# Value products on 64 columns of the array in turn, score products all on 128 rows, key and value biases as a 97th row

**Profiler page.** One profiled execution on the slowest core, in us unless ns is written; L12 is line 12 of the kernel. 1 busy time (PEld: TensorE's weight loads), 2 busy tenths in 40 slices (PEclk: granted clock), 3 DMA queues, 4 the chain that ended last, 5 costly groups with the idle time before them and its releaser, 6 DMA issues.

```text
span 376.1 us, 7356 instructions
## 1 busy us (share of the span) xinstructions
PE 343.0 (91%) x2341; PEld 310.0 (82%) x2341; DVE 216.5 (58%) x488; ACT 224.9 (60%) x505; POOL 213.4 (57%) x291
## 2 busy tenths in 40 slices
PE   7895769979999999999999995999999999999990
PEld 6573658757987888878899884999999999999990
DVE  5667878757966854667663791233343544435440
ACT  3638896734886764767876382455465564645640
POOL 9397979762674684831635178543364545645452
PEclk9999878998999999999999998799999999999996
DMA  7868684993352412103051031031132102221020
GB/s 198 263 165 240 146 204 93 245 201 69 77 118 62 84 44 76 19 4 121 2 185 39 0 114 56 0 108 41 53 84 84 56 28 73 58 67 56 28 84 28
DMA packets 42936, 34.51 MB, mean 92 GB/s; under 512 B 19371, under 2 KB 40398, under 8 KB 42910
## 3 DMA queue, kind: packets, MB, share of 16 engines
q1 hardware_dynamic: 39210, 26.35, 27.3%
q0 software_dynamic: 2864, 7.17, 6.0%
q10 hardware_dynamic: 835, 0.67, 0.7%
HBM read 22.35 MB, written 12.35 MB: 92 GB/s over the span
## 4 chain that ended last, share of the span: by engine, by line
PE 62%; POOL 9%; ACT 8%; issue 7%; DVE 5%; DMA 4%; SPq 2%; POOLq 1%; ACTq 0%; DVEq 0%
PE y_ps L1427 24%; PE h_ps L1427 15%; PE s_ps L1427 9%; PE bank L1427 8%; PE bank L1560 3%; DMA v_rows<-v 2%; SPq L520 2%; POOL hT_lo L692 2%; POOL sorted_dram L683 2%; DMA stage<-in_ctx 2%; ACT xn L942 1%; PE bank L1659 1%; ACT xn L860 1%; POOL probs L664 1%; ACT probs L912 1%
## 5 line engine op out<-in xcount | busy, mean ns | idle before, releaser
L1393 DVE TENSOR_TENSOR hT_lo<-h,hT_hi 128x256 fp32r<-128x256 f32 x72 | 31.8, 442 | 46.4 <-ACT h L1048 41.0
L664 POOL TENSOR_TENSOR probs<-probs,rinv 128x616 f32<-128x616 f32 x32 | 41.0, 1282 | 28.0 <-DVE rinv L1218 27.0
L1045 ACT ACTIVATE hT_hi<-h_ps,vec_cols 128x256 fp32r<-128x256 f32 x36 | 17.1, 476 | 45.6 <-PE h_ps L1427 41.3
L1427 PE MATMUL y_ps<-sw_hi,hT_hi 128*128 128x256 f32 x128 | 38.8, 303 | 3.9 <-POOL hT_lo L692 3.9
L1427 PE MATMUL y_ps<-ew_hi,hT_hi 128*128 128x256 f32 x144 | 41.6, 289 | 0.0
L1427 PE MATMUL y_ps<-ew_hi,hT_lo 128*128 128x256 f32 x144 | 40.3, 280 | 0.0
L1427 PE MATMUL y_ps<-ew_lo,hT_hi 128*128 128x256 f32 x144 | 40.3, 280 | 0.0
L692 POOL TENSOR_TENSOR hT_lo<-h,hT_hi 128x512 fp32r<-128x512 f32 (+1 forms) x25 | 26.8, 1074 | 23.4 <-ACT h L965 23.0
L960 ACT ACTIVATE hT_hi<-h_ps,vec_cols 128x512 fp32r<-128x512 f32 (+1 forms) x40 | 24.2, 604 | 23.1 <-PE h_ps L1427 22.7
L1427 PE MATMUL bank<-pT,v_diag 128*128 128x256 f32 (+1 forms) x160 | 36.5, 383 | 0.5 <-ACT pT L921 0.5
L793 POOL DMA_INDIRECT out<-final,scatter_token x18 | 19.4, 1076 | 30.7 <-DVE final L1412 16.1
(11 more groups left out here) (197 smaller groups left out, 1093.7 us busy)
## 6 DMA issues: line engine op xcount, KB each, us to landing
stage<-in_L_ffn_w SPq DMA_DIRECT2D x4, 1024.0 KB, 5.8
v_diag<-v_rows SPq DMA_DIRECT2D x8, 512.0 KB
sorted_dram<-empty_rows SPq DMA_DIRECT2D x10, 257.0 KB, 9.0
xs<-sorted_dram SPq DMA_DIRECT2D x10, 257.0 KB
stage<-in_L_ffn_sw SPq DMA_DIRECT2D x2, 1024.0 KB, 6.7
x_all<-in_x SPq DMA_DIRECT2D x1, 1536.0 KB, 11.4
part_dram<-x_all SPq DMA_DIRECT2D x3, 512.0 KB
k_dram<-probs SPq DMA_DIRECT2D x8, 154.0 KB, 2.6
```

The lines of the kernel that those rows point to most:

```text
L664: nc.gpsimd.tensor_tensor(pq, pq, rinv[:, b % 2, k, :].unsqueeze(2).to_broadcast([P, HG, KEYS]), ALU.mult).then_inc(p_ready, 1)
L1045: nc.scalar.activation(hT[0][:, c % HB, 0:RTOK], hidden_bank(c % 4)[:, 0:RTOK], ACT.Relu, bias=b1_sb[:, 1 + e, c:c + 1]).then_inc(h_hi, 1)
L1393: nc.vector.tensor_tensor(hT[1][:, c % HB, 0:RTOK], h32[:, c % 2, 0:RTOK], hT[0][:, c % HB, 0:RTOK], ALU.subtract).then_inc(h_lo, 1)
L1427: return nc.tensor.matmul(out_, lhsT, rhs, start=start, stop=stop, **kw)
```

**Starting point.**

- Median of 3 runs: 376.71 us (376.33 to 378.98)
- Profiled execution, own time: 378.11 us
- Profiled execution, span: 376.1 us
- PE (TensorE matmul) busy: 343.0 us, 91%
- ACT busy: 224.9 us, 60%
- DVE busy: 216.5 us, 58%
- POOL busy: 213.4 us, 57%
- Bytes moved by DMA: 34.51 MB, mean 92 GB/s

**Computes.**

```python
# attention: x (8, 256, 256), y = ctx (8, 77, 192)
q = (layernorm(x) @ wq + bq)     # per head 256 x 16
k = (y @ wk + bk)                # per head 77 x 16
v = (y @ wv + bv)
scores = einsum('bhqd,bhkd->bhqk', q, k) / sqrt(16)
attn = softmax(scores)
out = einsum('bhqk,bhkd->bhqd', attn, v)
x = x + tanh(g_xattn) * (out @ wo + bo)
# feed-forward on layernorm(x), hidden width 1024
routed = relu(xf @ w1[e] + b1[e]) @ w2[e] + b2[e]    # e = argmax of the gate
shared = relu(xf @ sw1 + sb1) @ sw2 + sb2
x = x + tanh(g_ffn) * (routed + shared)
```

**Patch.** The 616 key rows of a group are cut into chunks of 128, 128, 104, 128 and 128 rows, so that the first two chunks hold only keys of the group's first four heads, and the last two only keys of its last four. The products of these four chunks write 64 output columns each, alternating between the lower and the upper half; the middle chunk keeps 128 columns. The keys' low parts get a tile of the same layout as the high parts, with zeros in the rows beside them, and their products use 128 rows. The biases of keys and values are loaded as a 97th row of their weights, beside a row of ones in the turned context, and the vector instructions that added them go. Values come back in three transfers for each batch instead of two. Some small tiles share memory with others. The lists of steps of all five engines are in another order.

```diff
-ROWS = [min(P, GK - c * P) for c in range(CHUNKS)]
+MIDDLE = CHUNKS // 2
+ROWS = [GK - (CHUNKS - 1) * P if c == MIDDLE else P for c in range(CHUNKS)]
+ROW0 = [sum(ROWS[:c]) for c in range(CHUNKS)]
...
-LO_ON_POOL = (1, 3, 4, 5, 6)
+LO_ON_POOL = (1, 2, 4, 5, 6, 7)
...
-        k_lo1 = sb("k_lo1", [P, 2, GROUPS, HH, KEYS], F32R, scope=att)
+        k_lo2 = sb("k_lo2", [P, 2, 2 * GROUPS, HH, KEYS], F32R, scope=att)
...
-            sp.dma_start(wv_sb[:, :, :], wv.rearrange("(k p) d -> p k d", p=CK)).then_inc(wv_in, 16)
+            sp.dma_start(wv_sb[0:CK, :, :], wv.rearrange("(k p) d -> p k d", p=CK)).then_inc(wv_in, 16)
+            sp.dma_start(wv_sb[CK:CK + 1, 0, :], bv.rearrange("(o d) -> o d", o=1)).then_inc(wv_in, 16)
...
-                full = CHUNKS - 1
-                sp.dma_start(v_diag[:, n, 0:full, :, :].rearrange("p c g f -> p c (g f)"),
-                             v_dram[n, 0:full * P].rearrange("(c p) g f -> p c (g f)", p=P)).then_inc(v_in[n], 16)
-                sp.dma_start(v_diag[0:ROWS[full], n, full, :, :].rearrange("p g f -> p (g f)"),
-                             v_dram[n, full * P:GK].rearrange("p g f -> p (g f)")).then_inc(v_in[n], 16)
+                for c in (0, MIDDLE + 1):
+                    sp.dma_start(v_diag[:, n, c:c + MIDDLE, :, :].rearrange("p c g f -> p c (g f)"),
+                                 v_dram[n, ROW0[c]:ROW0[c] + MIDDLE * P].rearrange("(c p) g f -> p c (g f)", p=P)
+                                 ).then_inc(v_in[n], 16)
+                sp.dma_start(v_diag[0:ROWS[MIDDLE], n, MIDDLE, :, :].rearrange("p g f -> p (g f)"),
+                             v_dram[n, ROW0[MIDDLE]:ROW0[MIDDLE + 1]].rearrange("p g f -> p (g f)")).then_inc(v_in[n], 16)
...
-            nc.gpsimd.memset(k_lo1[:, :, :, :, :].rearrange("p n g h k -> p (n g h k)").bitcast(F32), 0.0
+            nc.gpsimd.memset(k_lo2[:, :, :, :, :].rearrange("p n g h k -> p (n g h k)").bitcast(F32), 0.0
                              ).then_inc(cleared[1], 1)
...
-            def value_rows(j):
-
-                pool.wait_ge(bv_in, 16)
-                pool.wait_ge(v_32, j + 1)
-                for n in range(2):
-                    ins = nc.gpsimd.tensor_tensor(v32[:, j % 2, n, :], v32[:, j % 2, n, :], bv_row[:, :], ALU.add)
-                ins.then_inc(v_rdy, 1)
...
-            act.dma_start(wk_sb, wk.rearrange("(k p) d -> p k d", p=CK)).then_inc(wk_in, 16)
+            act.dma_start(wk_sb[0:CK, :, :], wk.rearrange("(k p) d -> p k d", p=CK)).then_inc(wk_in, 16)
+            act.dma_start(wk_sb[CK:CK + 1, 0, :], bk.rearrange("(o d) -> o d", o=1)).then_inc(wk_in, 16)
...
-                nc.scalar.activation(to, key_bank(half, g), ACT.Identity, bias=bk_sb[:, g:g + 1]
-                                     ).then_inc(k_hi if rounded else k_32, 1)
+                nc.scalar.activation(to, key_bank(half, g), ACT.Copy).then_inc(k_hi if rounded else k_32, 1)
...
                     for half in range(2):
-                        mm(s_to[:, half, 0:HALF], q_stack[:, b % 2, g, half, tokens],
-                           k_hi2[:, b % 2, half * GROUPS + g, :, :].rearrange("p h k -> p (h k)"), True, False)
-                    for half in range(2):
-                        rows = slice(half * HR, (half + 1) * HR)
-                        ins = mm(s_to[:, half, 0:HALF], q_stack[rows, b % 2, g, half, tokens],
-                                 k_lo1[rows, b % 2, g, :, :].rearrange("p h k -> p (h k)"), False, True)
+                        for n, k_part in enumerate((k_hi2, k_lo2)):
+                            ins = mm(s_to[:, half, 0:HALF], q_stack[:, b % 2, g, half, tokens],
+                                     k_part[:, b % 2, half * GROUPS + g, :, :].rearrange("p h k -> p (h k)"), n == 0, n == 1)
...
                 for g in range(GROUPS):
-                    for c in range(CHUNKS):
-                        ins = mm(bank[m][:, g * SEQ:(g + 1) * SEQ], v_diag[0:ROWS[c], b % 2, c, g, :],
-                                 pT[0:ROWS[c], g * CHUNKS + c, :], c == 0, c == CHUNKS - 1)
+                    for n in range(MIDDLE):
+                        for half in range(2):
+                            c, cols = half * (MIDDLE + 1) + n, slice(half * HR, (half + 1) * HR)
+                            mm(bank[m][cols, g * SEQ:(g + 1) * SEQ], v_diag[:, b % 2, c, g, cols],
+                               pT[:, g * CHUNKS + c, :], g == 0 and n == 0, False, skip_group_check=True)
+                for g in range(GROUPS):
+                    ins = mm(bank[m][:, g * SEQ:(g + 1) * SEQ], v_diag[0:ROWS[MIDDLE], b % 2, MIDDLE, g, :],
+                             pT[0:ROWS[MIDDLE], g * CHUNKS + MIDDLE, :], False, True, skip_group_check=True)
```

More of the change, by code:

```diff
@@ L50 @@
 ROW = DIM + 1
-V_B1 = 2 * GROUPS
+V_B1 = GROUPS
 VECS = V_B1 + (1 + EXPERTS) * HC
@@ L79 @@
[L79 to L87, removed]
+    warm yt.0 yt.1 yt.2 yt.3 vt kp.0.0 kp.0.1 kp.1.0 kp.1.1 vp.0 in.0.0 vp.1 vp.2 qy.0.1 in.1.0 vp.3 sc.0.0
@@ new lines @@
+    sc.0.1 qy.1.1 sc.0.2 sc.0.3 tn.0.0.0 tn.0.1.1 in.2.0 sc.1.0 sc.1.1 qy.2.1 sc.1.2 in.3.0 sc.1.3 tn.0.2.1
+    tn.0.3.1 tn.0.4.0 qy.3.1 sc.2.0 in.4.0 sc.2.1 qy.4.1 in.5.0 sc.2.2 sc.2.3 va.0.1 qy.5.0 tn.1.0.1 sc.3.0
+    tn.1.1.1 tn.1.2.0 tn.1.3.1 tn.1.4.0 ou.0.1 va.1.0 tn.2.0.1 sc.3.1 in.6.1 ou.1.0 sc.3.2 tn.2.1.1 tn.2.2.1
+    tn.2.3.0 tn.2.4.1 n2.0.0.0 sc.3.3 va.2.1 tn.3.0.0 h.0.0 sc.4.0 h.0.1 tn.3.1.0 ou.2.1 y.0.0 h.0.2 tn.3.2.0
+    y.0.1 h.0.3 sc.4.1 y.0.2 qy.6.1 tn.3.3.0 h.0.4 sc.4.2 tn.3.4.1 h.0.5 y.0.3 h.0.6 y.0.4 sc.4.3 h.0.7 ct.0.0
@@ new lines @@
+    y.0.5 n2.1.0.1 y.0.6 va.3.0 n2.1.1.1 sc.5.0 y.0.7 ou.3.0 h.1.0 tn.4.0.1 h.1.1 sc.5.1 tn.4.1.0 tn.4.2.1 h.1.2
+    tn.4.3.0 h.1.3 sc.5.2 ct.1.1 in.7.0 y.1.0 h.1.4 tn.4.4.1 sc.5.3 qy.7.0 va.4.1 sc.6.0 tn.5.0.0 y.1.1 ou.4.0
+    tn.5.1.1 sc.6.1 h.1.5 y.1.2 tn.5.2.1 tn.5.3.0 h.1.6 tn.5.4.1 sc.6.2 y.1.3 va.5.0 tn.6.0.1 sc.6.3 h.1.7
+    tn.6.1.0 y.1.4 n2.2.0.1 sc.7.0 y.1.5 n2.2.1.0 y.1.6 sc.7.1 tn.6.2.1 y.1.7 h.2.0 tn.6.3.0 sc.7.2 tn.6.4.1
+    h.2.1 h.2.2 y.2.0 sc.7.3 ct.2.0 h.2.3 h.2.4 y.2.1 ou.5.1 h.2.5 va.6.0 y.2.2 tn.7.0.1 ou.6.0 h.2.6 tn.7.1.1
@@ L88 @@
+    y.2.3 tn.7.2.0 tn.7.3.1 y.2.4 y.2.5 tn.7.4.0 h.2.7 va.7.1 n2.3.0.0 y.2.6 n2.3.1.1 ou.7.0 y.2.7 ct.3.1 h.3.0
+    h.3.1 oth.0 h.3.2 h.3.3 y.3.0 h.3.4 y.3.1 h.3.5 y.3.2 y.3.3 y.3.4 h.3.6 h.3.7 n2.4.0.1 y.3.5 ct.4.0 y.3.6
+    y.3.7 h.4.0 h.4.1 h.4.2 y.4.0 h.4.3 y.4.1 y.4.2 h.4.4 h.4.5 y.4.3 h.4.6 h.4.7 xst.1 y.4.4 y.4.5 y.4.6 y.4.7
 """
 ACT_ORDER = """
-    yte.0 yte.1 wqhi yte.2 vce yte.3 wohi k32.0.0 khi.0.0 k32.0.1 nm.0 khi.0.1 k32.1.0 tanh khi.1.0 ine.0.0 nm.1
-    k32.1.1 khi.1.1 vpe.0 q32.0.1 vpe.1 ine.1.0 ex.0.0 q32.1.1 ex.0.1 qe.1 nm.2 ex.0.2 ine.2.0 ex.0.3 wh.0 nm.3
@@ L102 @@
-    he.28 he.29 he.30 he.31 xn2.4 n2e.4.0.0 he.32 he.33 othe.0 he.34 he.35 he.36 he.37 he.38 he.39 xse.1
+    yte.0 yte.1 wqhi yte.2 vce yte.3 nm.0 wohi k32.0.0 khi.0.0 k32.0.1 khi.0.1 k32.1.0 khi.1.0 tanh k32.1.1 nm.1
+    khi.1.1 vpe.0 ine.0.0 vpe.1 q32.0.1 ine.1.0 ex.0.0 q32.1.1 ex.0.1 qe.1 ex.0.2 ex.0.3 nm.2 te.0.0.0 nm.3
+    te.0.1.1 ine.2.0 nm.4 ex.1.0 q32.2.1 ine.3.0 ex.1.1 qe.2 te.0.2.1 wh.0 te.0.3.1 ex.1.2 te.0.4.0 ex.1.3 nm.5
+    q32.3.1 ine.4.0 nm.6 qe.3 ex.2.0 wh.1 nm.7 q32.4.1 ine.5.0 ex.2.1 qe.4 ex.2.2 vpe.2 vae.0.1 ex.2.3 te.1.0.1
@@ new lines @@
+    q32.5.0 te.1.1.1 te.1.2.0 te.1.3.1 te.1.4.0 ex.3.0 vae.1.0 te.2.0.1 ine.6.1 ex.3.1 te.2.1.1 xn2.0 te.2.2.1
+    te.2.3.0 vpe.3 te.2.4.1 n2e.0.0.0 ex.3.2 qe.5 ex.3.3 vae.2.1 te.3.0.0 he.0 he.1 te.3.1.0 ex.4.0 he.2
+    te.3.2.0 he.3 ex.4.1 q32.6.1 te.3.3.0 he.4 te.3.4.1 he.5 ex.4.2 he.6 xn2.1 qe.6 he.7 n2e.1.0.1 ex.4.3
+    vae.3.0 n2e.1.1.1 he.8 ex.5.0 te.4.0.1 he.9 te.4.1.0 te.4.2.1 te.4.3.0 ex.5.1 he.10 ine.7.0 he.11 ex.5.2
+    he.12 te.4.4.1 ex.5.3 q32.7.0 qe.7 vae.4.1 te.5.0.0 ex.6.0 te.5.1.1 he.13 te.5.2.1 te.5.3.0 ex.6.1 he.14
@@ L103 @@
+    te.5.4.1 ex.6.2 vae.5.0 xn2.2 te.6.0.1 ex.6.3 te.6.1.0 he.15 n2e.2.0.1 ex.7.0 n2e.2.1.0 te.6.2.1 ex.7.1
+    he.16 te.6.3.0 te.6.4.1 ex.7.2 he.17 he.18 wh.3 he.19 wh.2 ex.7.3 he.20 he.21 vae.6.0 te.7.0.1 he.22
+    te.7.1.1 te.7.2.0 te.7.3.1 te.7.4.0 xn2.3 he.23 vae.7.1 n2e.3.0.0 n2e.3.1.1 wh.4 wh.5 he.24 he.25 othe.0
+    he.26 he.27 he.28 he.29 xn2.4 he.30 he.31 n2e.4.0.1 he.32 he.33 he.34 he.35 he.36 he.37 he.38 he.39 xse.1
 """
 DVE_ORDER = """
-    s1.0 r1.0.0 r1.0.1 r1.0.2 r1.0.3 r1.0.4 r1.0.5 r1.0.6 r1.0.7 r1.0.8 r1.0.9 r1.0.10 r1.0.11 wqlo s1.1 rb kd.0
@@ L116 @@
-    su.7.3 val.6.1 x1.6.0 s2.3 ot.1.0 hl.23 ot.1.1 val.7.0 n2l.3.0.1 n2l.3.1.0 pl.2.1 ch.3 x1.7.0 hl.24 ad.2
-    s2.4 pl.3.1 wl.5 hl.26 wl.4 hl.31 ch.4 n2l.4.0.0 pl.4.1 seam ad.3 hl.32 hl.34 hl.39 xsl.1 ad.4
+    s1.0 r1.0.0 r1.0.1 r1.0.2 r1.0.3 r1.0.4 r1.0.5 r1.0.6 r1.0.7 r1.0.8 r1.0.9 r1.0.10 r1.0.11 r1.0.12 wqlo s1.1
+    rb r1.1.0 r1.1.1 r1.1.2 kd.0 r1.1.3 r1.1.4 r1.1.5 r1.1.6 kd.1 r1.1.7 r1.1.8 r1.1.9 dg wolo r1.1.10 r1.1.11
+    r1.1.12 inl.0.0 s1.2 s1.3 s1.4 s1.5 s1.6 inl.1.0 s1.7 sm.0.0 sd sm.0.1 ss.0.1 su.0.0 su.0.1 sm.0.2 sm.0.3
@@ new lines @@
```

(101 more changed lines are left out.)

34 lines of the change are left out of this document (removed).

**Outcome.** Run time went down by 4.5%.

| | before | after |
|---|---|---|
| Median time | 377.85 us (4 runs, 376.33 to 380.07) | 363.78 us (4 runs, 359.22 to 364.68) |
| Ratio to before | 1 | 0.9552, 95% interval 0.9425 to 0.9678 |
| The changed kernel once more, on another chip | 377.38 us (13 runs) | 359.84 us (4 runs); ratio 0.9559, interval 0.9476 to 0.9642 |
| Profiled execution, own time and span | 378.11 and 376.1 us | 362.94 and 361.2 us |
| PE busy | 343.0 us | 325.3 us |

Two of the four runs of the changed kernel are left out of the first ratio as disturbed, but not out of its median; by the ratio the gain is 4.5% of 377.85, 16.9 us. The second series has 4.4%, 16.6 us.

A forecast was written before the change was run, and what follows sets the result against it. The prediction took TensorE to bound the middle of the kernel. It summed 12 us from values, 2 us from scores and about nothing from biases to 14 us, took off 1 to 2 us, and forecast 364 us, range 357 to 372.

The forecast's parts named there:

- TensorE is the bound in the middle of the kernel: Between 160 and 200 us: TensorE is busy 39.26 of 40 us, DVE 28.36 and ACT 28.55.
- Two value products on opposite column halves run together; 1.5 us saved in a batch, 12 us in eight: Value products: 16 of 20 records take eight slots, so 4.24 us a batch becomes 2.5 plus some 0.2 for tiling.
- Score products on 128 rows save 0.08 us a quarter, 2 us: Scores: two 64-row products of 0.33 us become full-row ones at about 0.13 us each, in 28 quarters.
- Biases as a 97th row bring about nothing: At the start: small vector work goes and two tiny loads come, about nothing.
- 1 to 2 us are lost to DMA in the first batches, three transfers, and idle time near the end: First batches (DMA busy 0.88, three transfers, twice the clearing) and idle between 212 and 240 us: 1 to 2 us off.
- The other side that was named: Value products: column halves run one after the other, tiling changes cost 0.2 us or more a batch, transfers delay: 379 us.

**Why the prediction was right in time, and where its terms were off.**

The main cause of the measured gain of 16.6 to 16.9 us is time taken from TensorE by the way its array is split. Value products on opposite column halves overlap, and score products no longer change between the full array and halves of its rows. The two parts are of about the same size. With the value products back on 128 columns the kernel took 368.1 us, with the low-part score products back on 64 rows 368.4 us, with both back 374.6 us, against 359.8 us for the changed kernel and 377.4 for the kernel before; by ratios to the kernel before on the same chip the undoings cost 7.3, 6.9 and 13.4 us, each within 3 to 4 us. The second number may hold some clock, as those runs had a granted clock of 0.940 to 0.962 and the changed kernel's 0.958 to 0.984. The 3.2 us that are left go with the new order of the lists (2.0 us, with the old work) and with bias rows and regrouped keys (1.2 us, less than the runs can tell).

- *TensorE is the bound in the middle of the kernel.* Right, but not wholly: ahead of the routed loops it has 16.6 us less work and the loops start 13.7 us sooner, with 2.9 us more idle time.
- *Two value products on opposite column halves run together; 1.5 us saved in a batch, 12 us in eight.* The mechanism is right, and so is the size on TensorE: all eight batches went from 34.9 to 22.2 us, 12.7 us less. With the same products in blocks of one half a batch took 3.75 us instead of 2.84 and the kernel 366.5 us. What reaches the end was overrated: undoing the value part cost 7.3 us and not 12. In part this is since DVE is not ready for a TensorE that comes sooner: two waits for it grew by 3.0 us.
- *Score products on 128 rows save 0.08 us a quarter, 2 us.* This is the mis-sized term; it was worth 6.9 us by undoing it, 6.4 us by the starts. The sum left the two high-part products at their 0.38 us, but 0.09 us of that was the passage to the 64-row pair behind them: quarters at like places went from 0.71 to 0.57 us and from 0.80 to 0.65, by 0.14 us each. And the reading stopped at the start of the next instruction, which itself takes 0.10 us longer after a 64-row product when it is a product on fp32r parts (0.05 us for a transpose). The Trainium skill, page "TensorEngine Tiling (Array Packing)", section "Key Properties", says that a change of tiling mode drains TensorE; the trace fits this, with 0.09 us ahead of the 64-row pair and 0.10 us on the first full-array product behind it.
- *Biases as a 97th row bring about nothing.* Right within what can be told: 1.2 us together with the regrouped rows.
- *1 to 2 us are lost to DMA in the first batches, three transfers, and idle time near the end.* Some 2.9 us of idle time came, but not from there. TensorE's idle time rose by 1.8 us in the first 120 us, where the first value products start at 61.7 us against 60.5 before; yet with the new work, its three transfers too, in the old lists they started at 59.0 us, so the transfers are not what delays them. Between 160 and 200 us idle time rose from 0.7 to 3.3 us, by one wait of 3.1 us for DVE's sum into x. Between 212 and 240 us it fell from 3.9 to 3.3 us.
- *The order of the lists was not counted.* With the old lists the new work took 371.7 us, 1.5% under the kernel before and not 4.4%; the new lists on the old work brought 0.5%, 2.0 us. So the lists bring little of their own, but 10.9 us of the gain are there only with them.

That 364 us was met is in good part luck. The sum had 5 us too much for the values and 4 to 5 us too little for the scores, which cancelled, and nothing for the lists. It forecast a gain of 12 to 13 us, where 16.6 to 16.9 were measured; and single runs of the changed kernel lie between 358.9 and 364.7 us. The other side that was named, halves that run one after the other at 379 us, did not come: the halves overlap.

**What to carry to other kernels.**

Count what a tiled product costs to the start of the second instruction behind it, since the change back to the full array is paid there: a pair on 64 rows that ran wholly together was still slower, by 0.23 us on average with its neighbours, than the same pair with zeros beside it on 128 rows. Here tiling paid where many tiled products stand in a row and alternate between the halves (16 records between two changes, 1.6 us saved in a batch), and not for a lone pair. In a kernel whose engines walk fixed lists, look for a new order of the lists once a step on the bounding engine gets shorter: here 10.9 of 16.6 us of gain were missing with the old ones.
